# The early feed-forward tiles reordered: shift products first, Gelu table early, high halves ahead of the Gelus, fourth tile ahead of the first down product

### What is the reference?

```python
def reference(x, cond, ...):                      # x (8, 512, 512), cond (8, 512)
    emb = act_quant(cond)[:, None, :] @ weight_quant(w_proj).T + b_proj
    scale, shift = split(emb, 2)
    x = rmsnorm(x, rms_weight) * (1 + scale) + shift
    nx = ada_rmsnorm(x, cond, w_norm1, t1_w1, t1_b1, t1_w2, t1_b2)
    q, k, v = heads(nx @ wq + bq), heads(nx @ wk + bk), heads(nx @ wv + bv)   # 16 heads of 32
    q, k = rope(q), rope(k)
    probs = softmax(q @ k.T / sqrt(32))
    x = x + (probs @ v) @ wo + bo
    nx = ada_rmsnorm(x, cond, w_norm2, t2_w1, t2_b1, t2_w2, t2_b2)
    gate = gelu(nx @ w_gate)                      # exact Gelu; 512 -> 2048
    return x + (gate * (nx @ w_up)) @ w_down      # 2048 -> 512

def ada_rmsnorm(x, t, weight, w1, b1, w2, b2):
    scale, shift = split(silu(t @ w1 + b1) @ w2 + b2, 2)
    return x * rsqrt(mean(x * x) + 1e-5) * weight * (1 + scale) + shift
```

### What does the change do?

On TensorE the shift products of the tiles 0 and 1 move from behind the early products to ahead of them, into bank 7, whose up product then waits until they have been read; the sums of squares go to bank 1 and the broadcast of the inverse norm to bank 2. Tile 3's gate and up products now come before the down product of tile 0, which is followed by that of tile 1. On ScalarE a Gelu on one column is put ahead of the second normalisation, and all four high halves (`modulate`) come before the two Gelus; the copy of the inverse norm to SBUF comes after the first high half. On VectorE the shift products are read ahead of the first `scaled_low`; the order after the broadcast is two normalised slices and a low half, then the scalings of the early tiles between the other slices; the low halves of two weight parts of group 1 are moved.

```diff
@@ -204,6 +204,7 @@
         shift_bo = sb("shift_bo", [P, KT])
         z, ez = sb("z", [P, 2, KT]), sb("ez", [P, 2, KT])
         y = sb("y", [P, 2, 2 * KT])
+        gelu_ready = sb("gelu_ready", [P, 1])
         ssq, inv = sb("ssq", [P, 3, TT]), sb("inv", [P, 3, TT])
         half = sb("half", [P, TT])
 
@@ -601,6 +602,8 @@
                 for f in range(EARLY):
                     for u in "gu":
                         n, c = GU[(u, f)][0], "gu".index(u)
+                        if k == 0 and (u, f) == ("u", 1):
+                            pe.wait_ge(bias_set, 2)
                         pe.wait_ge(g_lo, c + 1)
                         for p, q in PARTS:
                             mm = nc.tensor.matmul(gu_bank[n], wgu[:, 0, p, c, k, f * P:(f + 1) * P], ux[:, q, k, :],
@@ -614,21 +617,22 @@
                 for i, (f, c) in enumerate((f, c) for f in range(EARLY) for c in range(2)):
                     for k in range(KT):
                         for p, q in PARTS:
-                            mm = nc.tensor.matmul(bank[0][:, TT + i:TT + i + 1], wgu[:, 0, p, c, k, f * P:(f + 1) * P], shift16[:, q, k:k + 1],
+                            mm = nc.tensor.matmul(bank[7][:, i:i + 1], wgu[:, 0, p, c, k, f * P:(f + 1) * P], shift16[:, q, k:k + 1],
                                                   start=(k == 0 and p + q == 0), stop=(k == KT - 1 and (p, q) == PARTS[-1]))
                 mm.then_inc(bias_summed, 1)
 
+            pe.wait_ge(g_lo, 2)
+            early_biases()
             early_features(0)
             early_features(1)
             pe.wait_ge(x2_set, KT)
             pe.wait_ge(folded, 3 * (KT - 1))
             for t in range(TT):
-                mm = nc.tensor.matmul(bank[0][:, t:t + 1], x2_squares[:, 0, t * P:(t + 1) * P], ones[:, 0:1], start=True, stop=True)
+                mm = nc.tensor.matmul(bank[1][:, t:t + 1], x2_squares[:, 0, t * P:(t + 1) * P], ones[:, 0:1], start=True, stop=True)
             mm.then_inc(ssq_done, 1)
             early_features(2)
-            broadcast(2, bank[1])
+            broadcast(2, bank[2])
             early_features(3)
-            early_biases()
 
             def gate_or_up(u, f, ks=range(KT)):
                 k, before = GU[(u, f)]
@@ -664,8 +668,11 @@
                     gate_or_up("u", f)
                 if f == EARLY:
                     pe.wait_ge(inv_copied, 1)
-                    pe.wait_ge(bias_set, 2)
-                down(f - 2)
+                elif f == EARLY + 1:
+                    down(0)
+                    down(1)
+                else:
+                    down(f - 2)
 
         @block.scalar
         def _(act):
@@ -831,7 +838,7 @@
 
             def scaled_high(k):
                 act.wait_ge(x2_set, k + 1)
-                nc.scalar.activation(ux[:, 0, k, :], x2T[:, k, :], ACT.Copy, scale=y[:, 1, k:k + 1]).then_inc(ux_hi, 1)
+                nc.scalar.activation(ux[:, 0, k, :], x2T[:, k, :], ACT.Identity, scale=y[:, 1, k:k + 1]).then_inc(ux_hi, 1)
 
             def x2_square(k):
                 nc.scalar.activation(x2_squares[:, k, :], x2T[:, k, :], ACT.Square).then_inc(squared, 1)
@@ -864,16 +871,15 @@
                     act.wait_ge(down_done, f - 2)
                 nc.scalar.copy(hT[:, 0, f % 3, :], hf[:, f % 2, :]).then_inc(h_hi, 1)
 
-            act.wait_ge(bcast_done, 3)
-            act.wait_ge(normed, KT + 1)
-            nc.scalar.copy(inv_all, bank[1]).then_inc(inv_copied, 1)
+            nc.scalar.activation(gelu_ready[:, :], half[:, 0:1], ACT.Gelu)
             modulate(1, [0])
+            act.wait_ge(normed, KT + 2)
+            nc.scalar.copy(inv_all, bank[2]).then_inc(inv_copied, 1)
+            for k in range(1, KT):
+                modulate(1, [k])
             gelu(0)
-            modulate(1, [1])
             gelu(1)
-            modulate(1, [2])
             h_high(0)
-            modulate(1, [3])
             h_high(1)
             for f in range(EARLY, FT):
                 for g, c in splits_at(0) + splits_at(1) if f == EARLY else []:
@@ -999,7 +1005,7 @@
             def normal(n, k):
                 if k >= 2:
                     dve.wait_ge(nx_lo, n * KT + k - 1)
-                src, by_feature, op, inv_ps = ((xT, emb[:, KT + k:KT + k + 1], ALU.add, bank[5]), (x2T, y[:, 1, k:k + 1], ALU.mult, inv_all if k else bank[1]))[n]
+                src, by_feature, op, inv_ps = ((xT, emb[:, KT + k:KT + k + 1], ALU.add, bank[5]), (x2T, y[:, 1, k:k + 1], ALU.mult, bank[2] if k < 2 else inv_all))[n]
                 nc.vector.scalar_tensor_tensor(out=y32[:, k % 2, :], in0=src[:, k, :], scalar=by_feature, in1=inv_ps,
                                                op0=op, op1=ALU.mult).then_inc(normed, 1)
 
@@ -1151,10 +1157,12 @@
                 nc.vector.scalar_tensor_tensor(out=ux[:, 1, k, :], in0=x2T[:, k, :], scalar=y[:, 1, k:k + 1], in1=ux[:, 0, k, :],
                                                op0=ALU.mult, op1=ALU.subtract).then_inc(ux_lo, 1)
 
-            dve.wait_ge(mod_step, 5)
             residual(0)
             dve.wait_ge(x2_set, 1)
             residual(1)
+            dve.wait_ge(bias_summed, 1)
+            for c, scale in enumerate((UNSCALE, 1.0)):
+                nc.vector.tensor_scalar(ff_bias[:, c::2], bank[7][:, c:2 * EARLY:2], scale, None, ALU.mult).then_inc(bias_set, 1)
             scaled_low(0)
             residual(2)
             residual(3)
@@ -1167,7 +1175,8 @@
             scaled_low(3)
             group_low(0, 2)
             group_low(1, 0)
-            token_sums(2, [(bank[0][:, 0:TT], TT)], 1e-5)
+            token_sums(2, [(bank[1][:, 0:TT], TT)], 1e-5)
+            group_low(1, 1)
 
             def gate_scale(f):
                 k, before = GU[("g", f)]
@@ -1189,26 +1198,20 @@
 
             dve.wait_ge(bcast_done, 3)
             normal(1, 0)
-            group_low(1, 1)
+            normal(1, 1)
+            normal_low(1, 0)
             dve.wait_ge(inv_copied, 1)
-            normal(1, 1)
             gate_scale(0)
-            dve.wait_ge(bias_summed, 1)
-            for c, scale in enumerate((UNSCALE, 1.0)):
-                nc.vector.tensor_scalar(ff_bias[:, c::2], bank[0][:, TT + c:TT + 2 * EARLY:2], scale, None, ALU.mult).then_inc(bias_set, 1)
             up_scale(0)
-            normal_low(1, 0)
-            gate_scale(1)
+            normal(1, 2)
             normal_low(1, 1)
-            normal(1, 2)
-            up_scale(1)
             normal(1, 3)
             normal_low(1, 2)
-            dve.wait_ge(bias_set, 2)
+            gate_scale(1)
+            normal_low(1, 3)
+            up_scale(1)
             early_gated(0)
-            normal_low(1, 3)
             early_gated(1)
-            group_low(1, 2)
 
             def gate_by_up(f):
                 k, before = GU[("u", f)]
@@ -1229,6 +1232,7 @@
 
             h_low(0)
             h_low(1)
+            group_low(1, 2)
             for f in range(EARLY, FT):
                 for g, c in splits_at(0) + splits_at(1) if f == EARLY else []:
                     group_low(g, c)
```

### What did one profiled run look like?

How to read it: one execution, slowest core, us unless ns; L and a number is a source line. 1 busy time by engine, 2 the same in 40 slices (tenths; PEclk the granted TensorE clock), 3 DMA queues, 4 the chain that set the end, 5 groups by cost and what they waited for, 6 DMA issues and landing times.

```text
span 310.6 us, 3805 instructions; the slowest of 8 cores (306.1 to 310.6 us)
## 1 busy us (share of the span) xinstructions
PE 276.2 (89%) x1420; PEld 134.7 (43%) x1420; DVE 181.3 (58%) x284; ACT 142.5 (46%) x225; POOL 11.5 (4%) x26
## 2 busy tenths in 40 slices
PE   0269959999999998999998997799999999999995
PEld 0169943446445443232323452344444444444442
DVE  0284978897999578762447967953343434341113
ACT  1523847533416466679876516552333333331110
POOL 0002010000000002020100010000000000000000
PEclk9999999998799999999999997999999999999999
DMA  6999979099920150005805050384000000000003
GB/s 112 324 339 321 346 266 267 23 126 118 119 35 12 30 191 0 19 0 151 273 1 203 2 203 0 127 281 179 26 1 0 0 2 0 0 2 0 0 0 135
DMA packets 8272, 32.86 MB, mean 106 GB/s; under 512 B 1184, under 2 KB 4896, under 8 KB 6176
## 3 DMA queue, kind: packets, MB, share of 16 engines
q1 hardware_dynamic: 8256, 32.64, 38.4%
HBM read 27.92 MB, written 1.05 MB: 93 GB/s over the span
## 4 chain that ended last, share of the span: by engine, by line
PE 69%; DVE 12%; DMA 7%; ACT 6%; issue 3%; SPq 2%; POOL 0%; ACTq 0%; DVEq 0%; POOLq 0%
PE ring L416 18%; PE pair L648 13%; PE pair L416 10%; PE ring L538 9%; DVE mx L1065 4%; DMA mods_w<-in_t 4%; PE pair L424 3%; PE pair L508 3%; PE pair L506 3%; DMA attn_area<-qhl 2%; PE pair L606 2%; PE ring L606 2%; PE pair L457 2%; PE pair L548 2%; SPq L303 1%
## 5 line engine op out<-in xcount | busy, mean ns | idle before, releaser
L648 PE MATMUL pair<-hT,attn_area 128*128 128x512 f16 x192 | 43.8, 380 | 1.1 <-DVE hT L1228 1.1
L1065 DVE TENSOR_REDUCE mx<-pair 128x1 f32<-128x512 f32 x64 | 39.3, 684 | 7.5 <-PE pair L506 7.2
L416 PE MATMUL pair<-nx,attn_area 128*128 128x512 f16 x168 | 40.2, 396 | 3.2 <-DVE nx L1011 3.2
L416 PE MATMUL ring<-nx,attn_area 128*128 128x512 f16 x168 | 37.4, 379 | 0.0
L784 ACT ACTIVATE probs<-pair 128x512 f32<-128x512 f32 x64 | 33.1, 604 | 2.7 <-PE pair L508 2.5
L538 PE MATMUL ring<-probs,v 128*64 128x512 f32 x128 | 31.0, 604 | 2.1 <-ACT osb L791 2.0
L648 PEld LDWEIGHTS pair<-hT,attn_area 128*128 128x128 f16 x192 | 18.7, 98 | 24.0 <-issue 1.6
L416 PEld LDWEIGHTS pair<-nx,attn_area 128*128 128x128 f16 x168 | 16.7, 101 | 25.3 <-DVE nx L1011 4.8
L416 PE MATMUL ring<-nx,wqkvo 128*128 128x512 f16 x96 | 23.9, 415 | 3.3 <-DVE nx L1009 3.1
L865 ACT CAST hT<-qb 128x512 f16<-128x512 f32 x16 | 9.9, 619 | 35.1 <-DVE qb L1220 31.8
L416 PEld LDWEIGHTS ring<-nx,attn_area 128*128 128x128 f16 x168 | 16.4, 98 | 19.8
(11 more groups left out here) (140 smaller groups left out, 343.6 us busy)
## 6 DMA issues: line engine op xcount, KB each, us to landing
mods_w<-in_gud SPq DMA_DIRECT2D x4, 1536.0 KB, 9.1
mods_w<-in_t SPq DMA_DIRECT2D x1, 3072.0 KB, 14.2
attn_area<-qhl SPq DMA_DIRECT2D x24, 128.0 KB, 7.2
stage<-in_gud SPq DMA_DIRECT2D x2, 1536.0 KB, 8.2
probs<-in_gud SPq DMA_DIRECT2D x2, 1536.0 KB, 7.8
probs<-in_w_proj SPq DMA_DIRECT2D x4, 512.0 KB, 10.3
mods_w<-in_t SPq DMA_DIRECT2D x1, 2048.0 KB, 19.4
attn_area<-in_wqkvo SPq DMA_DIRECT2D x2, 1024.0 KB, 22.8
```

What stands on the lines that cost most here:

```text
L416: mm = nc.tensor.matmul(ps, lhs(p, k), rhs(q, k), start=(k == 0 and p + q == 0), stop=(k == KT - 1 and (p, q) == PARTS[-1]))
L648: mm = nc.tensor.matmul(bank[m], wdn[:, f // GF % 4, p, f % GF, m * P:(m + 1) * P], hT[:, q, f % 3, :], start=(f == 0 and p + q == 0), sto ...
L1065: nc.vector.tensor_reduce(mx[:, h, t:t + 1], bank[n], AX_X, ALU.max).then_inc(bank_free[n], 1)
```

### How long did it take before?

| | before |
|---|---|
| time, median of 3 runs | 309.19 us (308.95 to 309.86) |
| the profiled execution, its own time | 312.42 us |
| its span on the slowest core (core 7) | 310.6 us |
| spans of the eight cores | 306.1 to 310.6 us |
| busy on that core: TensorE / VectorE / ScalarE | 276.2 / 181.3 / 142.5 us |
| granted TensorE clock, 150 to 172 us and 172 to 185 us | 1.00 |
| 185 to 198 us | 0.87 |
| 198 to 208 us and 208 to 213 us | 0.99 and 0.85 |
| 213 to 310 us | 1.00 |

### What was predicted before the run?

TensorE was taken as bound by a chain hopping between VectorE and ScalarE, not by its products. 1.8 us cost minus 6.1 us gain gives -4.3 us, and half a microsecond more from the clock gives 304.4 us, range 302.4 to 306.8.

### What happened to the run time?

New time over old: 0.9907, so faster.

The changed kernel takes 307.04 us (median, 306.05 to 308.68) where the kernel before took 309.86 us (308.95 to 310.25) beside it: ratio 0.9907, 95% interval 0.9887 to 0.9928, so 2.8 us or 0.9% faster. The gain is smaller than forecast: 307.04 us lies above the forecast of 304.4 us and just outside its range.

A forecast was written before the change was run, and what follows sets the result against it.

The forecast's parts named there:

- The gain behind the broadcast: Tile 3 follows tile 2 at once, at 191.4 us, where before work resumed at 197.52 us: 6.1 us gained.
- eleven VectorE operations of 0.7 us: After the broadcast: four slices, four low halves, two gate scalings, one up scaling; 7.7 us plus 0.3 us of hand-overs.
- the table load and the Gelus: On ScalarE the high halves no longer stand behind these, so the chain after the broadcast should run without gaps.
- The cost ahead of the early tiles: Shift products, their reads, first low half and hand-overs in a row: early products start at 174.1 us, 1.8 us later.
- the strongest way to slower: Longer pause ahead of early tiles drops the clock; 48 products lose 0.15 us each, 7 us, giving 312 us.
- Half a microsecond: Stretched matmuls behind the gaps (12 in 4.45 us) may run at a fuller clock, returning half a microsecond more.
- a cost of 1.34 us on the path: Shift products now stand in a row ahead of the early products, taking 1.34 us of the 1.8 us delay.
- the clock term: The half microsecond that might return if stretched matmuls behind the gaps run at a fuller clock.

### Why was the forecast right in direction and too large?

The kernel gained 2.8 us, where the forecast of 304.4 us had 4.8. The main cause of the measured gain is VectorE's and ScalarE's order behind the broadcast, the product that spreads the inverse norm over the partitions. With that order alone put back (and with it the low halves of two weight parts), and everything else of the change kept, the kernel took 310.86 us, level with before (ratio 1.0021, 0.9998 to 1.0045; the changed kernel has 0.9907). The slices of the normalised input that TensorE waits for no longer stand behind a low half of weights (1.22 us), the Gelus and a Gelu product, and fewer scalings come ahead of them. The gain fell short of the forecast because the broadcast itself came later than forecast.

The stage named below runs from the first of the last 12 products of the attention output to the work behind tile 2, the first tile on the normalised input; the early products are those of the tiles 0 and 1.

- *The gain behind the broadcast was forecast as 6.1 us, with eleven VectorE operations of 0.7 us running without gaps in place of the waits.* Right: from the broadcast to the work behind tile 2 passed 16.61 us before and 10.52 us after on cores with a full clock, 6.09 us less, and VectorE took 8.0 us from the first slice to the end of the fourth low half (181.40 to 189.40 us on core 0), as forecast. With the order of VectorE and ScalarE put back it was 13.98 us, so if the parts add, 3.46 of the 6.09 us lie in that order; with the down product alone put ahead of tile 3 again the stage grew by 1.37 us. The remaining 1.26 us were not tried singly. The forecast named the table load and the Gelus as what had stood in ScalarE's chain; with no early table load and the first Gelu ahead of the second high half the stage grew by only 0.5 us, because the load then ran while VectorE was still scaling. Before, ScalarE first waited 2.02 us for VectorE's reads of the shift products, and the load of 1.28 us came behind that wait; the change takes both out of the chain.
- *The cost ahead of the early tiles was forecast as 1.8 us, after which everything would merely be shifted.* This is the step that failed. The early products began 1.42 us later, less than forecast, but the broadcast came 2.56 us later on cores with a full clock and 3.07 us where the clock fell. The shift products themselves were sized well: with the first effect below removed, the broadcast came 1.65 us later on cores with a full clock. The sum left out two effects.
- *First, the moved low half of the up weights collides with GpSimd.* It was counted only as gone from behind the broadcast, not for where it went: beside the inverse norm, which GpSimd makes. The inverse took 1.95 us instead of 1.04 and TensorE waited 1.02 us for it. With VectorE held until the inverse was done, it took 1.04 us and the stage fell by 0.9 us, to 24.31 us, on cores with a full clock. The Trainium skill, "SBUF — State Buffer", section "Who interferes with whom", says that a VectorE instruction with two SBUF inputs contends with a GpSimd instruction that reads SBUF, and that the order of issue decides which of the two is blocked. The trace agrees: the low half (two inputs in SBUF) ran from 177.98 to 179.19 us, and the inverse, begun at 178.15, ended at 180.10, 0.91 us after it.
- *Second, the clock.* The forecast kept a fall of the clock ahead of the early tiles as the strongest way to slower, at 7 us for 48 products, but its sum had none. The fall came on three of the eight cores of the traced execution, and for the first twelve products only: they took 4.66 us instead of 2.9 (2.38 + 2.28 against 1.46 twice). On such cores the fall alone holds the broadcast at 3.07 us later, as the collision's wait is hidden behind it: with VectorE held until the inverse was done, the stage stayed at 25.6 us on the two cores whose clock fell. Against the cores with a full clock 0.44 us are left at the end of the stage. Two of the three cores had the longest spans (304.8 and 304.9 us, against 302.6 to 303.2 with a full clock), but these two had also begun the stage at least a microsecond later than the others.
- *Half a microsecond was to come back from a fuller clock behind the gaps.* This term had nothing to give. On seven cores of the trace of before the clock fell while tile 2 ran and on one it did not, yet the stage took 28.73 to 28.76 us on the seven and 28.74 us on the one: the slower products ended before the next low half was ready.
- *The shift products were put down as a cost of 1.34 us on the path, but only as the price of a gain.* They need not have cost anything: put back behind the early products, and read only behind the fourth low half, they delayed the first slice of tile 2 by 0.6 us, but the second slice had to wait for its low half all the same, and from the broadcast to tile 3 passed 10.53 us against 10.52. That kernel took 305.32 us, 1.7 us below the change, its stage was 23.50 us, and none of its eight cores showed a lowered clock in the early tiles.

The sum on the slowest core: 1.42 us to the early products, 1.64 us more to the broadcast, 6.16 us less behind it, in all -3.1 us; the time moved by -2.8 us. The forecast was -4.3 us for these terms and -0.5 us for the clock. So 1.3 us of the difference lie ahead of the broadcast and 0.5 us in the clock term; the rest lies between one trace and the medians.

### What carries over to other kernels?

When an operation leaves a critical chain, look at what runs where it lands: here 1.2 us of VectorE work left the chain and cost 0.9 us, on cores with a full clock, by holding up a GpSimd operation of 1 us that TensorE waits for. A short piece of work that seems to be in the way (the shift products) belongs into a wait that exists anyway, with its result read where nothing else waits for the reader; moved in front of the chain's start it delayed everything, behind it and read late it was free. The two corrections, the shift products behind the early products and the low half held until the inverse is done, were not tried together.

### What did the hardware show beyond what was expected?

- The same inverse of 128x4 elements on GpSimd took 1.04 us with VectorE idle and 1.95 us beside a 1.21 us VectorE operation that began 0.17 us before it, each on all eight cores of the kernels concerned.
- Of the kernels here, those with a pause of 0.98 us and 48 one-column products (1.34 us) ahead of the early products showed a granted clock of 0.89 over 170 to 185 us on two to four of eight cores; with 0.64 to 0.75 us and no one-column products there, no early product was slower. Whether the pause or the one-column products do it was not tried. Six products took up to 2.74 us there instead of 1.46, so for part of the stretch the clock was at the lower of its two levels (1.2 instead of 2.4 GHz). Which cores it hits differs between the traced executions.
- After the 5.5 us wait of the low half that was moved behind the fourth low half of the input, all eight cores of the traced execution ran at a granted clock of 0.81 or 0.82 from 200 us to the end. The traced executions of the other kernels ran the same products at 0.97 to 1.00 from 200 to 300 us. In the windows of core 0 (busy time of each engine, then granted clock):

```profile
185.00:200.00 15.00, 10.13 (x37) 4.18 (x38) 13.65 (x17) 8.71 (x12) 0.00 (x0) 0.75 0.32 99
200.00:250.00 50.00, 50.00 (x192) 20.66 (x190) 17.66 (x19) 14.60 (x20) 0.00 (x0) 0.81 0.22 66
250.00:330.00 80.00, 78.44 (x299) 32.31 (x297) 20.99 (x26) 15.34 (x22) 0.00 (x0) 0.81 0.03 10
```

  That is some 23 us of the 29 us that this kernel lost against the changed one (135.5 us from tile 3 to the end on this core, against 112.4 on the same core of the changed kernel). The Trainium skill, "TensorE: Matmul & The Clock Gate", section "Seeing it yourself", gives 13/16 of the clock for dense matmuls on three or more cores of a die. The value agrees with this 0.81; but the changed kernel ran the same products on all eight cores at 1.00, so here density alone did not bring it. Whether the wait did was not tried.
